# Non-local attention, second pass: part of the row sums moved to accumulating DMAs, exponentials regrouped by two banks

**Trace summary.** The page is one execution under the profiler, slowest core; times in us unless marked ns, Lnnn a source line. Parts: engine busy times, 40 slices in busy tenths (PEclk is TensorE's granted clock), DMA queues, the critical chain, the costliest instruction groups (busy, mean ns, idle before and its releaser), DMA issues.

```text
span 1905.8 us, 28655 instructions; the slowest of 8 cores (1902.1 to 1905.8 us)
## 1 busy us (share of the span) xinstructions
PE 1767.5 (93%) x11054; PEld 897.7 (47%) x11054; DVE 1843.7 (97%) x1946; ACT 1717.3 (90%) x2197; POOL 200.7 (11%) x278
## 2 busy tenths in 40 slices
PE   9999999999999999999999988788888888888888
PEld 6666666655545445554554543333333333333333
DVE  7999999989999999999999989999999999999998
ACT  7898888878888888888888869999999999999997
POOL 3472220000000000000000011000001000000010
PEclk9999999999999999999999998999999999999999
DMA  5000000020000000000000020000000000000000
GB/s 111 1 1 2 1 1 1 1 41 11 2 1 2 1 2 1 2 1 1 1 1 1 2 51 0 1 1 0 1 1 1 1 1 1 0 1 1 1 1 14
DMA packets 12082, 12.49 MB, mean 7 GB/s; under 512 B 504, under 2 KB 10120, under 8 KB 11880
## 3 DMA queue, kind: packets, MB, share of 16 engines
q1 hardware_dynamic: 11944, 10.65, 2.7%
HBM read 2.90 MB, written 0.59 MB: 2 GB/s over the span
## 4 chain that ended last, share of the span: by engine, by line
ACT 26%; PE 15%; issue 6%; DVE 6%; POOL 0%; ACTq 0%; DVEq 0%; POOLq 0%
ACT ps L760 18%; PE ps L466 6%; PE ps L476 5%; DVE negm L851 5%; ACT p_third L760 4%; ACT p_late L760 2%; PE ps L568 2%; ACT p_early L760 1%; PE ps L590 1%; PE ps L612 1%; DVE z_sb L819 1%; PE ps L481 0%; PE ps L508 0%; POOL vT L1031 0%; ACT p L701 0%
## 5 line engine op out<-in xcount | busy, mean ns | idle before, releaser
L851 DVE TENSOR_REDUCE negm<-ps 128x1 f32<-128x1024 f32 x648 | 739.9, 1216 | 13.6 <-PE ps L568 13.1
L701 ACT ACTIVATE p<-ps 128x1536 f32<-128x1536 f32 x432 | 604.1, 1450 | 86.4 <-PE ps L466 81.1
L838 DVE TENSOR_TENSOR psum_p<-p,psum_p 128x1536 f32<-128x1536 f32 (+1 forms) x426 | 665.1, 1620 | 6.8 <-ACT p L701 6.7
L568 PE MATMUL ps<-psd,th 128*128 128x512 f32 x1296 | 478.9, 452 | 117.9 <-ACT ps L760 67.6
L760 ACT ACTIVATE ps<-ps,negm 128x1024 f32<-128x1024 f32 x432 | 470.2, 1088 | 4.0 <-DVE negm L851 3.5
L807 DVE CUSTOM_DVE_ANT_1 absd<-ps,absd 128x920 f32<-128x920 f32 (+1 forms) x360 | 380.2, 1114 | 16.0 <-PE ps L402 14.1
L402 PE MATMUL ps<-psd,th 128*128 128x460 f32 (+3 forms) x1440 | 375.1, 399 | 2.8 <-DVE part L807 1.9
L568 PEld LDWEIGHTS ps<-psd,th 128*128 128x128 f32 x1296 | 195.6, 190 | 382.5 <-ACT ps L760 230.4
L466 PE MATMUL ps<-th,ph 98*128 98x512 f32 x1296 | 363.5, 415 | 5.1 <-ACT p L701 3.7
L655 ACT ACTIVATE absd<-ps 128x920 f32<-128x920 f32 (+1 forms) x360 | 323.7, 939 | 27.1 <-PE ps L402 11.6
L476 PE MATMUL ps<-p,gT 128*32 128x384 f32 x3456 | 337.8, 495 | 2.7 <-ACT z_sb L686 2.0
(11 more groups left out here) (99 smaller groups left out, 728.8 us busy)
## 6 DMA issues: line engine op xcount, KB each, us to landing
psd<-warm SPq DMA_DIRECT2D x3, 1152.0 KB, 14.6
x_sb<-x SPq DMA_DIRECT2D x9, 256.0 KB, 6.9
th<-warm SPq DMA_DIRECT2D x1, 1152.0 KB, 14.5
psd<-qk SPq DMA_DIRECT2D x6, 192.0 KB, 2.9
th<-qk SPq DMA_DIRECT2D x1, 576.0 KB, 6.7
out<-x_sb SPq DMA_DIRECT2D x2, 256.0 KB, 2.2
th<-qk SPq DMA_DIRECT2D x1, 384.0 KB, 4.6
w<-wpack SPq DMA_DIRECT2D x1, 338.0 KB, 8.8
```

What stands on the lines that cost most here:

```text
L568: mm = nc.tensor.matmul(buffer(r)[:, c, :], th[:, t * 128:(t + 1) * 128], psd[:, at:at + BANK], start=True, stop=True)
L701: nc.scalar.activation(p0[:, g % P_SLOTS, :], unit(g).rearrange("p a n -> p (a n)"), ACT.Exp)\
L838: nc.vector.tensor_tensor(total, mine, total, ALU.add).then_inc(p_summed, 1)
L851: nc.vector.tensor_reduce(negm[:, s, n, j:j + 1], buffer(r).rearrange("p a n -> p (a n)"), AX.X, ALU.max, negate=True).then_inc(t_max, 1)
```

**Starting point.**

| | before |
|---|---|
| time, median of 3 (lowest, highest) | 1909.63 us (1909.61, 1919.09) |
| the profiled execution: its time, its span | 1907.59 us, 1905.8 us |
| spans of the 8 cores | 1902.1 to 1905.8 us |
| granted TensorE clock of the cores | 0.991 to 0.995 |
| VectorE busy over the span | 1843.7 us (97%) |
| TensorE busy over the span | 1767.5 us (93%) |
| ScalarE busy over the span | 1717.3 us (90%) |
| GpSimd busy over the span | 200.7 us (11%) |

**Computes.**

```python
def _L0_conv_ref(x, Wg, bg, Wt, bt, Wp, bp, Wo, bo):
    ...
    g = proj(Wg, bg)
    theta = proj(Wt, bt)
    phi = proj(Wp, bp)
    scores = jnp.einsum('bcn,bcm->bnm', theta, phi)
    att = jax.nn.softmax(scores, axis=-1)
    y = jnp.einsum('bnm,bcm->bcn', att, g)
    o = jnp.einsum('bcn,oc->bon', y, Wo) + bo[None, :, None]
    return o.reshape(b, c, h, w) + x

def _L1_conv_ref(x, Wq, bq, Wk, bk, Wv, bv):
    ...
    attn = jnp.einsum('bnd,bdm->bnm', q, k)
    attn = jax.nn.softmax(attn, axis=-2)
    out = jnp.einsum('bcm,bnm->bcn', v, attn)
    return out.reshape(B, C, H, W) + x
```

**Modification.**

- In each key tile but the first and the last two of a third, one unit of the pair (the even one in even tiles, the odd one in odd tiles) has its fourth quarter, 384 columns, added by an accumulating DMA that GpSimd issues, into a sum that lies in the idle `psd` (`q3_sums`); VectorE adds the other three quarters. The first such DMA of each half in a third is a plain copy. The matmuls of ones per unit are gone, and the sums at the end of a third have one matmul more for each half, over the DMA's sum.
- The scores and exponentials of a pair are made in three steps of two banks (1024 columns) in place of two of three banks (1536). The steps do not coincide with units: the second step ends the first unit and begins the second.
- A slot of `p` is also waited for until the DMA that reads it has landed.
- The zeros of `psd` for the third pass, before two transfers of 1152 KB at the start of the second pass, are eleven pieces of 64 rows and 768 columns during it, and one behind the last sums.

```diff
--- before.py
+++ after.py
@@ -64,7 +64,7 @@
     UW = 3 * BANK
     THIRDS = N // (2 * UW)
     QW = UW // 4
-    QZ = (BANK - QW) // 2
+    ZW = 2 * QW
     P_SLOTS = 4
     TT = T // THIRDS
     B_UNITS = THIRDS * T * 2
@@ -210,6 +210,7 @@
         nm_in = [sem(f"nm_in{k}") for k in range(THIRDS)]
         st_mm, p_exp, p_summed, p_used = sem("st_mm"), sem("p_exp"), sem("p_summed"), sem("p_used")
         y_copied, z_mm, z_copied, z_inv, y_done = (sem(n) for n in ("y_copied", "z_mm", "z_copied", "z_inv", "y_done"))
+        q3_added = [sem(f"q3_added{u}") for u in range(2)]
         wo_mm, x1_done = sem("wo_mm"), sem("x1_done")
         q_zero, qk_mm, qk_hi_done, qk_done, k_in = (sem(n) for n in ("q_zero", "qk_mm", "qk_hi_done", "qk_done", "k_in"))
         q_in = [sem(f"q_in{k}") for k in range(X_SETS)]
@@ -299,13 +300,20 @@
             return dst[0:P3, c * BANK:(c + 1) * BANK], lo, bias
 
 
-        def by_array(g):
+        def by_dma(g):
 
             t, h = divmod(g % (2 * T), 2)
-            return t > 0 and t % 2 == h
-
-        def unit(g):
-            return ps[:, 3 * (g % 2):3 * (g % 2) + 3, :]
+            return 0 < t < T - 2 and t % 2 == h
+
+        def dma_sums(g):
+
+            return sum(by_dma(k) for k in range(g % 2, g + 1, 2))
+
+        def q3_sums(u):
+            return psd[:, u * QW:(u + 1) * QW].bitcast(F32)
+
+        def exps_of(g):
+            return 3 * (g // 2) + 2 + g % 2
 
         def v_bank(k):
             return ps[:, 7 if k <= V_EARLY else 6 + (k - V_EARLY - 1) % 2, :]
@@ -356,10 +364,15 @@
                 return sp.dma_start(dst[0:D, h * H + at:h * H + end].bitcast(F32),
                                     qk[D * group:D * group + D, at:end].bitcast(F32))
 
-            sp.wait_ge(s_max, A_UNITS)
-            for r in range(D, P3, D):
-                sp.dma_start(psd[r:r + D, :].bitcast(F32).rearrange("p (a n) -> p a n", n=128),
-                             warm[0:D, :].unsqueeze(1).broadcast_to((D, N // 128, 128))).then_inc(q_zero, 16)
+            def zero_rows(k, first, last):
+                return sp.dma_start(psd[first:last, k * ZW:(k + 1) * ZW].bitcast(F32).rearrange("p (a n) -> p a n", n=128),
+                                    warm[0:last - first, :].unsqueeze(1).broadcast_to((last - first, ZW // 128, 128)))
+
+            for k in range(1, N // ZW):
+                sp.wait_ge(p_summed, 32 * k)
+                zero_rows(k, D, P3).then_inc(q_zero, 16)
+            sp.wait_ge(z_mm, THIRDS)
+            zero_rows(0, D, K).then_inc(q_zero, 16)
             for k in range(X_SETS):
                 sp.wait_ge(qk_done, 4 * (k + 1))
                 move(psd, 0, k * X_SET, (k + 1) * X_SET).then_inc(q_in[k], 16)
@@ -456,15 +469,13 @@
             pe.wait_ge(ones_done, 1)
             pe.wait_ge(g_done, 1)
 
-            def scores0(g):
-                third, i = divmod(g, 2 * T)
-                t, h = divmod(i, 2)
-                if i == 0:
+            def scores0(pair, j):
+                third, t = divmod(pair, T)
+                if t == 0 and j == 0:
                     pe.wait_ge(nm_in[third], 32)
-                for c in range(3):
-                    at = (third * 2 + h) * UW + c * BANK
-                    mm = nc.tensor.matmul(unit(g)[:, c, :], ph[0:P3 + 2, t * 128:(t + 1) * 128],
-                                          th[0:P3 + 2, at:at + BANK],
+                for b in (2 * j, 2 * j + 1):
+                    at = (third * 2 + b // 3) * UW + b % 3 * BANK
+                    mm = nc.tensor.matmul(ps[:, b, :], ph[0:P3 + 2, t * 128:(t + 1) * 128], th[0:P3 + 2, at:at + BANK],
                                           start=True, stop=True)
                 mm.then_inc(st_mm, 1)
 
@@ -476,11 +487,6 @@
                     mm = nc.tensor.matmul(ps[D * q:D * q + D, 6 + g % 2, 0:QW], gT[:, t * D:(t + 1) * D],
                                           p0[:, g % P_SLOTS, q * QW:(q + 1) * QW],
                                           start=(i < 2), stop=False, skip_group_check=True)
-                if by_array(g):
-                    for q in range(4):
-                        mm = nc.tensor.matmul(ps[D * q:D * q + D, 6 + g % 2, QW:QW + QZ], ones[:, :],
-                                              p0[:, g % P_SLOTS, (q + 1) * QW - QZ:(q + 1) * QW],
-                                              start=False, stop=False, skip_group_check=True)
                 mm.then_inc(p_used, 1)
 
             def column_sums(third):
@@ -488,15 +494,12 @@
                 pe.wait_ge(p_summed, (third + 1) * 2 * T)
                 pe.wait_ge(y_copied, third + 1)
                 for u in range(2):
+                    pe.wait_ge(q3_added[u], 16 * dma_sums((third + 1) * 2 * T - 2 + u))
                     for q in range(4):
-                        nc.tensor.matmul(ps[D * q:D * q + D, 6 + u, QW:QW + QZ], ones[:, :],
-                                         psum_p[:, third % 2, u, q, QW - QZ:QW],
-                                         start=False, stop=True, skip_group_check=True)
-                for u in range(2):
-                    for q in range(4):
-                        mm = nc.tensor.matmul(ps[D * q:D * q + D, 6 + u, 0:QW - QZ], ones[:, :],
-                                              psum_p[:, third % 2, u, q, 0:QW - QZ],
-                                              start=True, stop=True, skip_group_check=True)
+                        mm = nc.tensor.matmul(ps[D * q:D * q + D, 6 + u, 0:QW], ones[:, :], psum_p[:, third % 2, u, q, :],
+                                              start=True, stop=(q < 3), skip_group_check=True)
+                    mm = nc.tensor.matmul(ps[3 * D:4 * D, 6 + u, 0:QW], ones[:, :], q3_sums(u),
+                                          start=False, stop=True, skip_group_check=True)
                 mm.then_inc(z_mm, 1)
 
 
@@ -510,8 +513,8 @@
                                           yn[:, THIRDS * h + k // 4, :], start=True, stop=True)
                 mm.then_inc(wo_mm, 1)
 
-            scores0(0)
-            scores0(1)
+            for j in range(3):
+                scores0(0, j)
 
             k = THIRDS - 1
             pe.wait_ge(nm_lo, k + 1)
@@ -519,10 +522,10 @@
             nc.tensor.transpose(ps[0:TT, 6, 128:256], nml[:, k * TT:(k + 1) * TT], ident[:, :]).then_inc(nm_t, 1)
             for pair in range(B_UNITS // 2):
                 third, t = divmod(pair, T)
-                for g in (2 * pair, 2 * pair + 1):
-                    pe.wait_ge(p_exp, g + 1)
-                    if g + 2 < B_UNITS:
-                        scores0(g + 2)
+                for j in range(3):
+                    pe.wait_ge(p_exp, 3 * pair + j + 1)
+                    if pair + 1 < B_UNITS // 2:
+                        scores0(pair + 1, j)
                 if pair == 0:
                     pe.wait_ge(nm_copied, 1)
                 if third and t == 0:
@@ -562,7 +565,7 @@
                 if t == 0 and j in (0, 3, 6):
                     pe.wait_ge(q_in[j // 3], 16 * (3 if j == 0 else 2))
                 if t == 0 and j == 0:
-                    pe.wait_ge(q_zero, 32)
+                    pe.wait_ge(q_zero, 16 * (N // ZW))
                 for c in range(2):
                     at = CHUNKS[j][c] * BANK
                     mm = nc.tensor.matmul(buffer(r)[:, c, :], th[:, t * 128:(t + 1) * 128], psd[:, at:at + BANK],
@@ -682,24 +685,33 @@
                 act.wait_ge(z_mm, third + 1)
                 if third:
                     act.wait_ge(y_done, 2 * third)
-                nc.scalar.activation(z_sb[:, :, 0:QW - QZ], ps[:, 6:8, 0:QW - QZ], ACT.Copy)
-                nc.scalar.activation(z_sb[:, :, QW - QZ:QW], ps[:, 6:8, QW:QW + QZ], ACT.Copy).then_inc(z_copied, 1)
-
-            for g in range(B_UNITS):
-                third, i = divmod(g, 2 * T)
-                if g == 2:
+                nc.scalar.activation(z_sb[:, :, :], ps[:, 6:8, 0:QW], ACT.Copy).then_inc(z_copied, 1)
+
+            def slot_free(g):
+
+                if g >= 0:
+                    act.wait_ge(p_used, g + 1)
+                    act.wait_ge(p_summed, g + 1)
+                    if by_dma(g):
+                        act.wait_ge(q3_added[g % 2], 16 * dma_sums(g))
+
+            p_pairs = p0[:, :, :].rearrange("p s n -> p (s n)")
+            for e in range(3 * B_UNITS // 2):
+                pair, j = divmod(e, 3)
+                third, t = divmod(pair, T)
+                if e == 3:
                     act.wait_ge(nm_t, 1)
                     maxima_out(THIRDS - 1, ps[:, 6, :]).then_inc(nm_copied, 1)
-                if third and i == 2:
+                if third and t == 1 and j == 0:
                     products_out(third - 1)
-                if third and i == 3:
+                if third and t == 1 and j == 2:
                     sums_out(third - 1)
-                act.wait_ge(st_mm, g + 1)
-                if g >= P_SLOTS:
-                    act.wait_ge(p_used, g - P_SLOTS + 1)
```

(32 more changed lines are left out.)

**Predicted.** VectorE's additions were taken to bound the second pass: 27.6 us saved in 207 pairs, 1.6 us lost in six, 26 us less, minus 3 us for stalls. Predicted 1887 us, between 1876 and 1965 us; chance of faster 0.60.

**After the run.** Faster: a run takes 0.57% less time than it did.

Timed against each other, the changed kernel took 0.9943 of the time of the kernel before, with a 95% interval of 0.9923 to 0.9963: about 11 us faster, where 22.6 us were forecast. Executions in which a die ran at a lower granted clock (about 0.87 to 0.90 in place of 0.99) are left out of it on both sides. The changed kernel's median over all of its 20 executions was 1907.18 us; the profiled one took 1907.05 us.

What follows compares the result with a forecast made beforehand.

Steps and rivals of the forecast that it cites:

- the additions that became full at the ends of the thirds: Second pass, six pairs at the ends of the thirds: VectorE's short addition becomes a full one, 1.6 us more.
- I expect 3.5 to 4 us with issue included, just inside: Accumulating DMA, second pass: 192 KB lands within the about 4.0 us before its slot is written again.
- the 4.0 us that the slot leaves: Slot read by the accumulating DMA: written again four exponentials after data is ready, about 4.0 us at 5.96 us per two pairs.
- the 3 us that it took off: Second pass: 3 us off the gain for stalls between two engines so close, ScalarE fitting with 0.05 us to spare.
- The rest of the sum: Second pass: 27.6 us from shorter additions in 207 pairs, 1.6 us back, 26 us less; 3 us off for stalls.
- The zeroing pieces: Second pass: the eleven zeroing pieces wait on nothing critical; no time given to them.
- VectorE as the limit: Second pass, 216 pairs: VectorE's additions set the pace, 3.117 us a pair before and 2.98 us after.
- Exponentials of 1024 columns: ScalarE, second pass: about 1026 ns each, three in an estimated 2.93 us, fitting the pair with 0.05 us to spare.
- The strongest way to the other side: Accumulating DMA landing in 5 us: 3.475 us a pair, 0.36 us more over 207 pairs, about 1984 us; slower 0.28.

**Why the gain was half of the forecast.**

**The main cause.** The slot of `p` that an accumulating DMA reads isn't free until the DMA has landed. Half of the DMAs land within 3.0 us of their issue, but 17 to 20 of 207 on each core only 3.8 to 5.8 us behind it, and then ScalarE mostly stands still: 12.0 to 18.1 us in the second pass, depending on the core, 15.5 us on average. With the same DMAs reading a tensor that never changes, so that no slot waits for them, the second pass (from the first exponential to the end of the last addition, median of the cores) fell from 680.0 us to 667.9 us and the kernel took 0.9861 (0.9803 to 0.9919) of the time before instead of 0.9943. In sum: the steady pair (the median distance between the first exponentials of neighbouring pairs) fell by 0.119 us, 25.7 us over 216 pairs; the pass fell from 691.7 us by 11.7 us; 12.1 of the missing 14.0 us came back when nothing waited for the DMAs. The other 2 us are not measured apart; for the additions that became full at the ends of the thirds 1.6 us had been forecast.

**The step that failed: "I expect 3.5 to 4 us with issue included, just inside".** The prediction weighed one landing time against the 4.0 us that the slot leaves, found it just inside, and gave the waits for landings no term in its sum; the 3 us that it took off were for stalls between VectorE and ScalarE. The bound was right: from the issue of a DMA to the exponential that may have to wait for it there are 3.8 us, a steady pair waits for no DMA, and the usual landing was even earlier than expected, at 3.0 us. What was put at nothing are the landings beyond the bound. They measured 15.5 us of waits, and 12 us of time. The rest of the sum holds in total: with no slot waiting for a DMA the pass fell by 23.8 us, where the sum had 23 us (26 less 3). A transfer that has to be back within a margin of 0.8 us, 207 times in a row, is to be costed by its slow tenth.

**What makes a landing late.** In the trace none of the some 1,200 DMAs (eight cores) with neither a load of instructions nor one of the pieces that zero `psd` beside them landed over 3.8 us. Loads of TensorE's instructions, 16 KB in one packet, that began 1.5 to 2.3 us behind the DMA's issue, while its packets were on the DMA engines, had a late landing in 45 of 45 cases; those that began up to 1.5 us behind it in 2 of 123. With the loads halved (three of four products left out) the late landings beside them fell from 13 to 15 a core to 5 or 6, and the waits for DMAs from 15.5 us to 10.0 us a core. The moment counts as much as the number: with the exponentials left at three banks there were as many loads (37 in the pass), but with no piece near only 3 began in that stretch in place of 45, and the late landings beside a load were 6 to 8 a core. That the loads take part is shown; how is not. Plain transfers of 16 KB aimed at the same stretch mostly began behind the DMA's packets instead of among them, and there they made hardly any landing late; of five that did begin among them, in a run with such transfers at changing moments, four had a late landing, too few to tell. The page "Runtime: NRT & Kernel Launch" of the Trainium skill (section Terms) says that the instruction memory of an engine is refilled in blocks of 16 KiB; the packets of queue q8 in this trace, the one whose bytes go with TensorE's matmuls and weight loads, are 16,384 bytes, while those of q14, of the same kind, are 8,192. The page "DMA: Bandwidth & Descriptors" (section "Queues, rings and completion order") of the Trainium skill says that a DMA engine goes round the rings that have work and changes only between packets. The plain transfers agree with it as far as they waited for a turn (1.7 to 2.4 us to their start instead of 1.33 us); no run here shows on which ring or engine the loads went.

**The zeroing pieces.** The prediction gave them no part in the time. They have one in the waits: of the 15.5 us a core 1.7 us were for DMAs with a piece alone beside them and 3.6 us for DMAs with a piece and a load. What they cost in time is not shown. With all eleven at the start the pass took 680.6 us, but there they met the first DMAs of the pass, and 3.6 us of waits a core stood in its first 30 us.

**VectorE as the limit: the right number from half of the mechanism.** The prediction took VectorE's additions alone as the pace, 3.117 us a pair before and 2.98 us after, and so 26 us. The steady pair went from 3.140 us to 3.021 us, which is 25.7 us over 216 pairs. But with VectorE's second addition cut by a quarter as well the pair stayed at 3.021 us, and VectorE idled 93.0 us instead of 21.0 us. So the pace of the changed kernel is that of TensorE and ScalarE: TensorE has no idle time in a steady pair, and the first exponential waits 0.16 us for its scores. The additions, 2.99 us a pair by their records, lie just below; with three of the four products of a unit left out the pair was 3.001 us, with neither TensorE nor VectorE idle. That the number came out is luck in part: the two limits happen to lie 0.03 us apart. The prediction also gave the regrouping no part in the gain. It was needed: with the exponentials left at three banks the pair was 3.12 us, and with the regrouping alone 3.128 us. No run takes the matmuls of ones away alone.

**Exponentials of 1024 columns.** Forecast 1026 ns, measured 1028 ns, three in 2.85 us by the timeline. ScalarE kept up.

**The strongest way to the other side** was a usual landing of 5 us and a kernel of 1984 us. The usual landing was 3.0 us; a landing near 5 us was the rare one.

**The span of the slowest core** in the profiled execution shows none of this, 1905.3 us beside 1905.8 us. On cores 0 to 3, with a mean clock of 0.99, the spans of the changed kernel are 1891.0 to 1894.6 us, 9.8 to 13.2 us under those of before. On two others (6 and 7) the first pass, which the change leaves as it was, took 14 us longer at a mean clock of 0.81 for over 100 us.

**What to carry to other kernels.**

Where a transfer frees a buffer that a busy engine is to write again, take the time from issue to landing of every one of them, not the median, and set the slow ones against the margin: 18 of 207 beyond it cost half of the gain. A margin of 4.4 us in place of 3.8 us (exponentials left at three banks) had 26 of 64 late landings waited for, and not 126 of 145. Loads of instructions are among the things that make them slow, and a program with more matmuls has more of them. Where two engines are busy all the time, cut the work of each by itself before naming one as the limit, and look whether the cut shortened that engine's work: here a quarter less of an addition moved the pair by nothing, and leaving out three products of four shortened them by 0.02 us in a pair, and the pair by as much.

**What the runs showed of the hardware.**

- An accumulating DMA of 128 rows of 1536 bytes within SBUF lands 3.0 us behind its issue by GpSimd in the median (2.9 us at the least), a plain copy of the same bytes 2.1 to 2.6 us. GpSimd is busy 0.86 us and 0.57 us with them. By the fit on "DMA: Bandwidth & Descriptors" in the Trainium skill (section "Anatomy of one DMA — SWDGE (gpsimd) path", 2.0 us and the bytes at 436 GB/s) it would be an estimated 2.45 us; the plain copies lie about it, the accumulating ones 0.5 us above.
- A load of 16 KB of TensorE's instructions came 37 times in the 680 us of the second pass and took 0.9 to 1.9 us. A DMA landed late (at 4.5 us on average instead of 3.0 us) in all 45 cases where the load, with no zeroing piece near, began 1.5 to 2.3 us behind its issue, and in all 28 with half of the loads.
- A plain transfer of 16 KB issued by SyncE began 1.33 us behind its issue, and 1.7 to 2.4 us behind it where it met the packets of an accumulating DMA.
- Products in four different column groups run side by side: a pair's 16 matmuls of the trace took 1.50 us, the 4 of one column group 1.48 us.
- VectorE's additions weren't slowed by GpSimd's 207 DMAs: 1752 and 1753 ns for 1536 columns with and without them.
